# One plain block of 512 columns and 14 Strassen pairs in place of two blocks and 12 pairs, with a rearranged opening

## The edit

The plain part shrinks from 1,024 to 512 columns and the pairs grow from 12 to 14. With one plain block, the second pass over the residual (reload of `base`, `rest_of_output`) is gone. The two inverse square roots of a token tile are powers of -0.5 on GpSimd instead of two Newton steps on VectorE; for tiles 5 to 7 GpSimd computes all the coefficients. Normalizing is spread over three engines for tiles 0 to 4. Tile 6 of x has a buffer of its own, the last transfer of a tile is split in two, and the host lays x out in the order of its transfers. The sums of A and of the first pair's B stand interleaved with the evictions of the last plain tiles (the seam), and the first pair takes its products in another order. Some blocks, cut:

```diff
-DS = NO * 512
+DS = 512
 NP = (D - DS) // 256
-ARRIVAL = [("x", 0), ("w", 1), ("x", 1), ("w", 2), ("b", 0), ("w", 1), ("x", 2), ("w", 3), ("x", 3), ("w", 3),
-           ("x", 4), ("w", 3), ("x", 5), ("w", 4), ("x", 6), ("w", 3), ("x", 7), ("b", 1)]
-TANH_BEFORE = [1, 4, 7, 10, 13, 16, 20, 26]
+ARRIVAL = [("x", 0), ("w", 1), ("x", 1), ("w", 3), ("x", 2), ("w", 3), ("x", 3), ("w", 3),
+           ("x", 4), ("w", 3), ("b", 0), ("x", 5), ("w", 3), ("x", 6), ("x", 7)]
+TANH_BEFORE = [1, 4, 7, 10, 13, 16, 16, 17]
+SPREAD = 5
+XPIECES = [(0, 1024), (1024, 1024), (2048, 1024), (3072, 512), (3584, 512)]
+FIRST_PRODUCTS = ["M5", "M3", "M4", "M2", "M7", "M6", "M1"]
...
+    todo += products(5, range(10))
+    join(6, [], products(5, range(10, PPB)))
+    todo += products(6, range(8))
+    join(7, [], products(6, range(8, PPB)))
+    todo += products(7, range(4))
+    todo.append(("S",))
+    todo += products(7, range(4, 13))
+    todo.append(("R", 0))
+    todo += products(7, range(13, PPB))
...
-    before = {4: 0, 5: 1, 6: 4, 7: 5}
+    x_of = [xs[0], xs[1], late[0], late[1], xs[0], xs[1], xs6, xs[1]]
+    before = {4: 0, 5: 1, 7: 5}
...
-        for c, e in enumerate("APAP"):
+        for c, e in enumerate("DAPP" if t < SPREAD else "APAP"):
...
+        def powers(t):
+            gpsimd.wait_ge(s_v, 2 * t + 1)
+            gpsimd.tensor_tensor(co[:, 1:2], co[:, 0:1], half[:, :], ALU.pow).then_inc(s_pw, 1)
+            gpsimd.wait_ge(s_v, 2 * t + 2)
+            gpsimd.tensor_tensor(co[:, 4:5], co[:, 3:4], half[:, :], ALU.pow).then_inc(s_pw, 1)
...
 # vector, behind tile 7's statistics
+        split()
+        evict(5)
+        wait_transposed(vector, 7, NCH - 1)
+        for i in range(4):
+            add_tile(i, tiles(sA2), quarter(1, 0), quarter(1, 1), ALU.add)
+        sums(0, ["S6", "D12"])
+        evict(6)
+        for i in range(4):
+            add_tile(i, quarter(0, 1), quarter(0, 1), quarter(1, 1), ALU.subtract)
+        sums(0, ["S7", "D21"])
+        for i in range(4):
+            if i == 3:
+                evict(7)
+            add_tile(i, quarter(1, 0), quarter(1, 0), quarter(0, 0), ALU.subtract)
+        for i in range(4):
+            add_tile(i, tiles(sA1), quarter(0, 0), quarter(1, 1), ALU.add)
```

More of the change, by code:

```diff
@@ L20 @@
 NT = TOK // 128
-NO = 2
 PPB = 16
@@ L78, in join, with products @@
         todo.extend(filler[4:])
[L79 to L87, removed]
+        todo.extend(("U", t, q) for q in ready)
+    def products(t, pieces):
+        return [("U", t, q) for q in pieces]
     for p in range(PPB):
-        filler = [("U", t, 0, p) for t in joined]
+        filler = [("U", t, p) for t in joined]
         if p in JOIN:
@@ L137, in build_nc, with part @@
     wr = [sb(f"wr{i}", [128, PW], F32) for i in range(RING)]
[L140 to L144, removed]
+    room = sb("room", [128, 62 * 1024], BF16)
+    def part(kb, size, dt=BF16):
+        v = room[:, kb * 512:(kb + size) * 512]
         return v.bitcast(F32) if dt == F32 else v
[L147 to L156, removed]
+    xs = [part(0, 16, F32), part(16, 16, F32)]
+    h2b = part(32, 8)
+    bb = part(48, 2, F32)
+    wp = part(52, 32)
+    base = [part(84 + 2 * t, 2, F32) for t in range(NT)]
+    xs6 = part(100, 16, F32)
+    sA5, sA2, sA1 = part(0, 16), part(16, 16), part(32, 16)
+    CT = [[part(84 + 8 * p + 4 * o, 4, F32) for o in range(2)] for p in range(2)]
     def C(j, q):
         return CT[j % 2][q[1]][:, 512 * q[0]:512 * (q[0] + 1)]
-    srow, brow = part(early, 40, 4, F32), part(early, 44, 4, F32)
+    srow, brow = part(52, 4, F32), part(56, 4, F32)
     slot = {}
     for i, n in enumerate(["B22", "B12", "B11", "B21", "S6", "S7"]):
-        slot[n, 0], slot[n, 1] = part(early, 48 + 4 * i, 4), part(late, (16, 20, 24, 28, 48, 40)[i], 4)
+        slot[n, 0], slot[n, 1] = part(100 + 4 * i, 4), part(60 + 4 * i, 4)
     consts = sb("consts_sb", [128, 74], F32)
@@ L192, in build_nc @@
     s_base = sem("s_base")
-    s_b0 = [sem(f"s_b0{i}") for i in range(2)]
+    s_bb = sem("s_bb")
+    s_scaled = sem("s_scaled")
     s_nD = sem("s_nD")
-    s_x = [[sem(f"s_x{i}_{c}") for c in range(NCH)] for i in range(4)]
+    s_x = [[sem(f"s_x{i}_{c}") for c in range(len(XPIECES))] for i in range(4)]
     s_w = [sem(f"s_w{i}") for i in range(RING)]
-    s_rb = [sem(f"s_rb{t}") for t in range(NT)]
     s_y = [sem(f"s_y{t}") for t in range(NT)]
     s_cf = sem("s_cf")
+    s_mv = sem("s_mv")
+    s_v = sem("s_v")
+    s_pw = sem("s_pw")
+    s_step = sem("s_step")
+    s_ab = sem("s_ab")
     s_nA = sem("s_nA")
@@ L231, in build_nc @@
     for u in todo:
[L232 to L243, removed]
+        if u[0] == "U" and u[2] == 0:
+            bank_of[u[1]], bank_free[u[1]] = free.pop(0)
+        if u[0] == "U" and u[2] == PPB - 1:
+            closed.append(u[1])
+            free.append((bank_of[u[1]], len(closed)))
+    pool = [(b, ("ev", n)) for b, n in free] + [(6, ("rc", 4)), (7, ("rc", 4))]
+    order_of = [FIRST_PRODUCTS] + [PRODUCTS] * (NP - 2) + [LAST_PRODUCTS]
     nth_product = {(j, m): len(PRODUCTS) * j + i + 1 for j in range(NP) for i, m in enumerate(order_of[j])}
@@ L291, in load_x @@
         def load_x(t):
-            for c in range(NCH):
+            for c, (at, width) in enumerate(XPIECES):
                 if t in before:
-                    wait_normalized(sync, before[t], c)
+                    for n in range(at // CW, at // CW + 1):
+                        wait_normalized(sync, before[t], n)
                     if c == 0:
-                        sync.wait_ge(s_base, before[t] + 1)
-                sync.dma_start(x_of[t][:, c * CW:(c + 1) * CW],
-                               x_h[t * 128:(t + 1) * 128, c * CW:(c + 1) * CW]).then_inc(s_x[t % 4][c], 16)
+                        sync.wait_ge(s_scaled, before[t] + 1)
+                sync.dma_start(x_of[t][:, at:at + width],
+                               bass.AP(x_h, 128 * (t * D + at), [[width, 128], [1, width]])
+                               ).then_inc(s_x[t % 4][c], 16)
         def load_w(w):
@@ L334, in _, with after_step, coefficients @@
     def _(gpsimd):
+        steps = []
+        def after_step(instruction):
+            instruction.then_inc(s_step, 1)
+            steps.append(1)
+            gpsimd.wait_ge(s_step, len(steps))
+        def powers(t):
[3 more added lines that the diff above has]
+            gpsimd.tensor_tensor(co[:, 4:5], co[:, 3:4], half[:, :], ALU.pow).then_inc(s_pw, 1)
+        def coefficients(t):
+            p = t % 2
+            mean, var = mv[p][:, 0:1], mv[p][:, 1:2]
+            v, r, w, q, y = (co[:, i:i + 1] for i in range(5))
+            s1 = s1a[:, t:t + 1]
+            gpsimd.wait_ge(s_mv, t + 1)
+            after_step(gpsimd.tensor_scalar(v, var, 1.0, EPS, ALU.mult, ALU.add))
+            after_step(gpsimd.tensor_tensor(r, v, half[:, :], ALU.pow))
+            after_step(gpsimd.tensor_scalar(s1, r, 2.0, 1.0, ALU.mult, ALU.add))
+            after_step(gpsimd.tensor_scalar(w, var, s1, s1, ALU.mult, ALU.mult))
+            after_step(gpsimd.tensor_scalar(q, w, 1.0, EPS, ALU.mult, ALU.add))
+            after_step(gpsimd.tensor_tensor(y, q, half[:, :], ALU.pow))
+            for c in range(NCH):
+                wait_normalized(gpsimd, t - 2, c)
+            after_step(gpsimd.tensor_scalar(cf[p][:, 0:1], y, s1, aa[:, :], ALU.mult, ALU.mult))
+            gpsimd.tensor_scalar(cf[p][:, 1:2], cf[p][:, 0:1], mean, -1.0,
+                                 ALU.mult, ALU.mult).then_inc(s_cf, 1)
+            gpsimd.tensor_scalar(b1a[:, t:t + 1], r, mean, -2.0, ALU.mult, ALU.mult).then_inc(s_ab, 1)
         def normalize(t):
@@ L344, in serve, with scale_residual, add_bias @@
         def serve(i):
-            t, ot = closed[i]
+            t = closed[i]
             gpsimd.wait_ge(s_ev, i + 1)
[L348 to L359, removed]
-            gpsimd.tensor_scalar(base[t][:, :], x_of[t][:, 0:512], s1a[:, t:t + 1], None,
-                                 ALU.mult).then_inc(s_tmp, 1)
-            gpsimd.wait_ge(s_tmp, t + 1)
-            gpsimd.tensor_tensor(base[t][:, :], base[t][:, :], bb[0][:, :], ALU.add).then_inc(s_base, 1)
+            gpsimd.dma_start(y_h[t * 128:(t + 1) * 128, :], base[t][:, :]).then_inc(s_y[t], 16)
+        def scale_residual(t):
+            gpsimd.tensor_scalar(base[t][:, :], x_of[t][:, 0:512], s1a[:, t:t + 1], None,
+                                 ALU.mult).then_inc(s_scaled, 1)
+        def add_bias(t):
+            gpsimd.wait_ge(s_scaled, t + 1)
+            gpsimd.tensor_tensor(base[t][:, :], base[t][:, :], bb[:, :], ALU.add).then_inc(s_base, 1)
+        after_step(gpsimd.memset(half[:, :], -0.5))
+        gpsimd.wait_ge(s_const, 16)
         for t in range(NT):
+            if t < SPREAD:
+                powers(t)
+            else:
+                coefficients(t)
             normalize(t)
[L367 to L371, removed]
+            scale_residual(t)
+            if t == SPREAD:
```

(125 more changed lines are left out.)

163 lines of the change are left out of this document (38 added, 125 removed).

## The program it belongs to

```python
x1 = x + layernorm(x)-attention part      # with b = 1 the softmax is over one score, so msg = q
#   h = layernorm(x);  _L0_attn_ref(h) = h + h;  x1 = x + 2 h
y  = layernorm(x1) @ (aa * tanh(kk * weight)).T + bias
out = x1 + y                              # x is (1, 8192, 4096) f32, weight is (4096, 4096) f32
```

## The kernel as it stood

| what | before |
|---|---|
| median of 3 runs | 468.62 us |
| span of the profiled execution (slowest of 8 cores, 458.3 to 467.6) | 467.6 us |
| TensorE matmul busy | 435.5 us (93%), 2,255 matmuls |
| VectorE busy | 303.8 us (65%) |
| ScalarE busy | 194.5 us (42%) |
| GpSimd busy | 222.5 us (48%) |
| DMA | 116.39 MB, mean 249 GB/s |
| chain of waits | PE 79%, DMA 12%, ACT 3%, DVE 3%, issue 2% |

### One profiled run, no edit

One profiled execution on the slowest core, in us unless ns is written; L12 is line 12 of the kernel. 1 busy time (PEld: TensorE's weight loads), 2 busy tenths in 40 slices (PEclk: granted clock), 3 DMA queues, 4 the chain that ended last, 5 costly groups with the idle time before them and its releaser, 6 DMA issues.

```text
span 467.6 us, 7197 instructions; the slowest of 8 cores (458.3 to 467.6 us)
## 1 busy us (share of the span) xinstructions
PE 435.5 (93%) x2255; PEld 210.0 (45%) x2255; DVE 303.8 (65%) x463; ACT 194.5 (42%) x182; POOL 222.5 (48%) x204
## 2 busy tenths in 40 slices
PE   2656799999979999999999999999999999999997
PEld 2633445554534444444444444444444444444444
DVE  2776777792080999999674848565666666657552
ACT  0487778747833403233524252423333333333000
POOL 0236334437140862756737475647273738375300
PEclk9967999999989999999999999999999999999999
DMA  7999997996999828689996969595959595977101
GB/s 172 314 302 301 321 332 251 301 277 185 287 303 304 291 95 264 208 237 301 316 330 204 332 193 356 171 340 164 352 177 323 184 310 195 313 238 258 64 23 69
DMA packets 36469, 116.39 MB, mean 249 GB/s; under 512 B 4816, under 2 KB 5072, under 8 KB 36432
## 3 DMA queue, kind: packets, MB, share of 16 engines
q1 hardware_dynamic: 23472, 84.43, 57.1%
q0 software_dynamic: 5760, 18.88, 13.1%
q10 hardware_dynamic: 7200, 12.62, 7.3%
HBM read 99.14 MB, written 16.78 MB: 248 GB/s over the span
## 4 chain that ended last, share of the span: by engine, by line
PE 79%; DMA 12%; ACT 3%; DVE 3%; issue 2%; DVEq 0%; SPq 0%; ACTq 0%
PE acc L785 62%; PE acc L763 14%; DMA wr<-wpieces 6%; DMA early<-x 6%; PE acc L728 2%; DVE stats L451 1%; ACT late L636 1%; ACT early L644 1%; ACT h2T L654 1%; ACT early L636 0%; PE acc L747 0%; SPq L297 0%; DVEq L452 0%; DVE sc L441 0%; DVE sc L437 0%
## 5 line engine op out<-in xcount | busy, mean ns | idle before, releaser
L694 ACT ACTIVATE late<-wr,consts_sb 128x1024 bf16<-128x1024 f32 x48 | 53.4, 1143 | 99.5 <-PE acc L785 40.5
L694 ACT ACTIVATE early<-wr,consts_sb 128x1024 bf16<-128x1024 f32 x48 | 53.3, 1144 | 82.0 <-DMA wr<-wpieces 37.6
L785 PE MATMUL acc<-h2T,late 128*128 128x512 bf16 (+1 forms) x400 | 84.9, 370 | 0.0
L785 PE MATMUL acc<-h2T,early 128*128 128x512 bf16 x384 | 84.8, 379 | 0.0
L763 PE MATMUL acc<-early,h2T 128*128 128x512 bf16 x256 | 61.1, 390 | 5.3 <-ACT early L636 5.3
L785 PEld LDWEIGHTS acc<-h2T,late 128*128 128x128 bf16 x400 | 39.2, 98 | 44.0 <-issue 0.2
L763 PE MATMUL acc<-late,h2T 128*128 128x512 bf16 x256 | 58.4, 384 | 0.0
L785 PEld LDWEIGHTS acc<-h2T,early 128*128 128x128 bf16 x384 | 37.6, 98 | 45.3
L552 DVE SCALAR_TENSOR_TENSOR late<-acc,late 128x512 f32<-128x512 f32 x48 | 33.2, 692 | 34.6 <-PE acc L785 31.5
L391 POOL TENSOR_TENSOR early<-early 128x512 f32<-128x512 f32 x24 | 34.9, 1452 | 41.3 <-DMA early<-xt 27.0
L552 DVE SCALAR_TENSOR_TENSOR early<-acc,early 128x512 f32<-128x512 f32 x48 | 33.2, 692 | 32.6 <-PE acc L785 27.0
(11 more groups left out here) (62 smaller groups left out, 441.0 us busy)
## 6 DMA issues: line engine op xcount, KB each, us to landing
wr<-wpieces SPq DMA_DIRECT2D x128, 512.0 KB, 8.0
early<-x SPq DMA_DIRECT2D x24, 512.0 KB, 12.1
early<-xt POOLq DMA_DIRECT2D x24, 256.0 KB, 7.1
late<-xt POOLq DMA_DIRECT2D x24, 256.0 KB, 6.3
yt<-early ACTq DMA_DIRECT2D x24, 256.0 KB, 5.5
yt<-late ACTq DMA_DIRECT2D x23, 256.0 KB, 6.4
h2T<-x SPq DMA_DIRECT2D x8, 512.0 KB, 19.1
y<-late POOLq DMA_DIRECT2D x16, 256.0 KB, 8.0
```

The lines of the kernel that those rows point to most:

```text
L694: scalar.activation(slot[b, j % 2][:, k * PW:(k + 1) * PW], wr[w % RING][:, :], AF.Tanh, bias=0.0, scale=kk[:, :]).then_inc(s_wt, 1)
L785: mm = tensor.matmul(acc[bank][:, 128 * cols.start:128 * cols.stop], slot[b, j % 2][:, k * 128:(k + 1) * 128], a[:, cols, k * 128:(k + 1) ...
```

## Measured

Change in run time: +0.94%.

| | before | after |
|---|---|---|
| median (4 runs each) | 468.61 us | 473.86 us (472.73 to 474.66) |
| ratio after / before | | 1.0094 (95% interval 1.0051 to 1.0138) |
| span of the profiled execution | 467.6 us | 471.5 us |
| matmul busy on that core | 435.5 us, x2255 | 431.3 us, x2227 |
| GpSimd busy | 222.5 us | 258.7 us |

The change makes the kernel slower by 0.9% (the quotient of the two medians is 1.011). TensorE has less to do, as forecast, and the pairs begin 53 us earlier on the mean core. The lines on the pairs' start and on the waits are read from each core's timeline of TensorE: its first matmul of line 785 (786 after), and the waits printed behind it. The last line is read from each core's timeline of VectorE.

What follows compares the result with a forecast made beforehand. Transfers of x and weights bound the opening, then TensorE alone from 174.4 us. From 468.6 us, minus 18.6 net for the earlier, longer pairs, plus 4 of stalls, it forecast about 454 us, 445 to 463.

Steps and rivals of the forecast that it cites:

- TensorE's work: Whole kernel: 256 plain matmuls (54.6 us) give way to 224 pair matmuls (47.8 us), 6.8 us less for TensorE.
- the pairs begin at about 108 us instead of 174.4: End of the opening: an earlier start of the pairs removes 66 us; 47.8 us of added pairs leave net minus 18.6.
- the statistics should end near 89 us: Opening, tile 7: statistics end near 89 us instead of 101.7, as seven fewer weight pieces ahead save 12.8 us.
- a count of 23 weight pieces ahead of tile 7: Opening's loads: 23 pieces ahead of tile 7 before, 16 now; seven of 0.52 MB at 287 GB/s are 12.8 us.
- the seam costs 3 to 5 us of stalls: First two pairs: TensorE stalls 3 to 5 us, as M1 needs a B sum that follows VectorE's first product read.
- the first read at 129 us: Seam: VectorE reads the first product near 129 us, after sixteen A sums of 1.2 us, B sums and evictions.
- transfers of some 260 GB/s would keep TensorE fed: Transfers: same bytes in less time, about 260 GB/s, where 270 GB/s at share 0.84 had kept TensorE fed.
- The way to the other side: Pairs 0 to 2: late weights and sums, TensorE waiting through several pairs, its clock falling; costs 20 us, ends at 470.
- The chance of 0.05 for being slower: Whole kernel: chance 0.05 of slower by over 1%, beside 0.87 faster by over 1% and 0.08 within 1%.

## Afterwards

### Why the prediction was wrong

The forecast was 454 us, 3% faster; the kernel takes 473.9 us and is 0.9% slower (ratio 1.0094, 1.0051 to 1.0138). The gain was expected from an earlier start of the pairs, and a small loss at their first products. Two things were wrong: the start moved by 53 us and not by 66, and the loss was 10 us and not 4. The main cause is that the second plain block had been the cover under which VectorE's sums, GpSimd's residual and the first pair's weights became ready. Before the change four of these sums took 8.03 us beside GpSimd's adds, and TensorE ran on through plain work. Without the block they stand in TensorE's way, at the end of the opening and in the first two pairs. On the mean core the pairs begin 52.6 us earlier and their matmuls take 48 us more, which leaves some 4.5 us; against it stand about 10 us that TensorE loses in the first two pairs (6.5 us of waits, the rest the slower clock behind them and the row matmuls). The mean span of the cores grows by 5.2 us. The largest single part shown: with GpSimd's residual of the first pair cut to one column, and nothing else changed, the ratio fell to 0.9915, 1.8% or 8.4 us less.

- **TensorE's work: right.** 256 plain matmuls out, 224 of pairs in. In the pairs a matmul still takes 213 to 214 ns, and 14 pairs take 338.3 us without waits. TensorE's busy time fell by 4.2 us (431.3 from 435.5, on two different cores) and not by the 6.8 of the sum; of the 2.6 us between, 1.3 are the 32 matmuls behind the longest wait, which took 8.40 us and not 7.07, and the rest stays open.

- **That the pairs begin at about 108 us instead of 174.4, which removes 66 us: wrong, the first failed step.** On the mean core the pairs began at 169.4 us before and at 116.8 after: 53 us, against 47.8 us of added pairs. Of the 14 us missing, 5 were never there: 174.4 us is the start on the core that began last, and a difference of starts has to be taken on the mean core. Another 4.6 lie in "the statistics should end near 89 us", which came from a count of 23 weight pieces ahead of tile 7 before and 16 now. The load list and the trace before have 20 pieces ahead of tile 7, not 23. Four pieces less are 7.3 us at the same 287 GB/s, not 12.8; on the mean core tile 7's statistics ended at 93.6 us and not at 100.0, 6.4 us earlier. The last 4.2 us lie behind the statistics: from there to the pairs the forecast had 19 us, and it took 23.2. Three things were in the way there.
  1. Tile 7 took tile 5's buffer, and its load waited until tile 5 was normalized; on the slowest core the transfers were busy only 0.60 of 70 to 118 us. With a buffer of its own the statistics ended at 89.9 us on the mean core, and the ratio fell from 1.0094 to 1.0013, 0.8%.
  2. GpSimd, which got the coefficients of tiles 5 to 7, then had them in one queue with normalizing, residual and biases. Put in a better order, it let the pairs begin 3.7 us earlier (111.0 us), but TensorE's waits behind that grew from 6.8 to 7.9 us and no time was gained (ratio 0.9990).
  3. Part of the reason can be the weights: with the better order the ring of four weight pieces had stood still and the first pair waited for tanh, VectorE 4.9 us and ScalarE 3.5 us on one core. With the first pair's weight loads cut to a sixteenth as well, the ratio fell to 0.9933; the intervals overlap a little and the pairs began no earlier, so this is a weak sign and not shown. What also stayed is the next point: on one core looked at in each of the two runs, the last four sums still took over 8 us beside GpSimd's residual.

- **That the seam costs 3 to 5 us of stalls: the right place, sized too small, the second failed step.** The prediction named the mechanism: sixteen sums, then the first read, then the sum of B that the product M1 needs. It took 1.2 us a sum from rows in which GpSimd was idle, and forecast the first read at 129 us. It came at 145.1 us. Some 10 us of that are the late start on this core. The rest is that its sums ran beside GpSimd's residual: four took 8.90 us and three 5.64 us, where four take 4.63 us and three 3.49 us with that residual cut to one column. The trace before the change had shown that price, 8.03 us for four. TensorE lost 11.6 us in the pairs on the slowest core: 8.5 us of waits, the rest lower clock behind them and the row matmuls. With the residual cut its waits fell from 6.5 to 2.0 us on the mean core, and the ratio to 0.9915. That edit takes out the longer sums and GpSimd's own time at once, so how much each gave is not told apart. The Trainium skill ("SBUF — State Buffer", section "Who interferes with whom") says that a VectorE instruction with two SBUF inputs contends with a GpSimd instruction that reads SBUF, one of them blocked while the other holds the shared port. The trace agrees, in both directions: beside GpSimd's adds and multiplications VectorE's sums took up to 2.29 us in place of 1.2, GpSimd's add of 128x512 took 2.06 us beside the sums and 1.27 us while VectorE waited (in the run with tile 7's own buffer), and its multiplication of a single column 2.18 us beside sums at tile 5, 0.34 us at tile 7.

- **That transfers of some 260 GB/s would keep TensorE fed: right on most cores only.** On seven of the eight cores of the changed kernel TensorE ran from 162 us to its end without a wait; core 6 waited 0.5 us near 195 and 2.2 us near 208 us. Once the seam was relieved, some cores waited again near 190 to 205 us, for loads of x transposed, residual and sums in turn (7.05 us on GpSimd, then 2.35 and 2.94 us on TensorE).

- **The way to the other side, late weights and sums, TensorE waiting through several pairs and 470 us: the right direction, half of the loss.** Sums and weights were late and the clock fell, but TensorE waited in the first two pairs and not through several, and lost 10 us there and not 20. That the time still passed 470 us is the smaller gain of the start. The chance of 0.05 for being slower was too low: the gain was a small difference of large numbers (66 less 47.8), and on the mean core it was 53 less 47.8, so that a loss at the first pairs a few microseconds larger than charged turned its sign.

- **Do the causes add up to the forecast?** In the sum they do: 13.8 us less from the start of the pairs and about 6 us more in the first pairs make the 20 us between forecast and result. By experiment, with a buffer of its own for tile 7, GpSimd's queue in the better order and its residual of the first pair cut to one column, all together, the ratio is 0.984, about 461 us on the first chip, which gives back 12 of the 20 us. Five of the other eight are the start that was read on the last core, which no edit can give back; the rest is that the pairs begin at 111 us, not 108, and lose a little more than was charged. The weight loads cut as well gave nothing more (0.9876, intervals overlap); there some cores wait near 190 to 205 us, and why the load of x transposed lands late on some cores and not on others stays open. Why some cores begin the pairs up to 8 us later than others in one execution, and so end later, stays open too. A kernel without the sums of A themselves has no measured time, nor has one with a deeper ring.

### What to carry to other kernels

A stage that looks replaceable because TensorE does fewer matmuls without it can be the cover for everything else. Before taking it away, lay out each other engine's queue from the last arriving input to the first product, with sums, evictions and residuals, and see what VectorE and GpSimd do at the same time: if both read SBUF, take the length of their instructions from rows where they overlap, as the trace before the change often has them. A load that reuses a buffer is priced by when the buffer's last reader ends, and on an in-order queue all loads behind it pay too. Count in the trace how many loads stand ahead of a transfer. Take gains of start times from the mean of the cores, and look at the slowest for losses.

### What the runs showed of the hardware

- VectorE's bf16 sum of 128x2048 took 1.16 to 1.22 us alone and up to 2.29 us beside GpSimd's f32 tensor_tensor of 128x512, which itself went from 1.27 to 2.06 us (add) and from 1.28 to 2.25 us (multiplication): both slowed. Four sums and the four GpSimd instructions beside them took 8.90 us, where an estimate from the times alone (4 of 1.22 and 4 of 1.27 us) gives 10.0 us for all of them one after the other, so the two engines worked nearly in turn.
- After a wait of 6.00 us TensorE ran 32 matmuls in 8.40 us, not 7.07; the granted clock over 140 to 160 us was 0.91, which is a part of the time at the lower level of 1.2 GHz, the rest at 2.4 GHz. In the run with GpSimd's queue in the better order a wait of 6.02 us was followed by 32 matmuls in 9.21 us. So a wait of TensorE costs more than its length; here 1.3 to 2.1 us more.
- A power of -0.5 of one column took 0.56 to 0.58 us on GpSimd. The steps from a tile's statistics to its scale and shift took 4.1 us there, from 97.4 to 101.5 us, where VectorE needed 4.7 us before (102.2 to 106.95 us); beside VectorE's sums, at tile 5, they took 7.2 us.
- On one chip and in one execution, the cores' spans of the same program differ by 7 to 12 us at nearly the same clock (0.97 to 0.99), before the change as after. The start of the pairs differed by up to 9.5 us (164.7 to 174.3 us before the change).
